# Four graph layers on one core: linear score terms gathered by TensorE, maxima from the table, stream unrolled

### What does this kernel compute?

```python
# layer 0: attention over the edges and one loop per node; H = 4 heads of 64
xl = (x @ Wl).reshape(n, H, 64)
xr = (x @ Wr).reshape(n, H, 64)
msg = xl[src] + xr[dst]
act = where(msg > 0, msg, 0.2 * msg)
e = einsum('ehd,hd->eh', act, att)
m = segment_max(e, dst)
p = exp(e - m[dst])
alpha = p / (segment_sum(p, dst)[dst] + 1e-16)
out = segment_sum(alpha[..., None] * xl[src], dst) @ W_up
# layers 1 to 3: dense matmuls with neighbour sums over the same edges
```

### What was edited?

The linear terms stay in SBUF as two fp32r parts (high and low, eight columns a tile of sources). In the stream, TensorE gathers them with four more matmuls a group, and VectorE copies them behind each head's 64 products, so that the reduction runs over 66 elements and the table holds the whole score. The messages have two PSUM banks and the terms one. The softmax stage takes the maximum alone from the table, and ScalarE reads the table itself. The hardware loops of six groups on SyncE, ScalarE, TensorE and VectorE become straight code with constant addresses; waits on `ready` inside them go, and fewer table entries are loaded into TensorE's registers. The first phase no longer transposes and stores the linear terms, and adds them to the scores of the node loops instead.

```diff
@@ first phase
-            eng.wait_ge(lin_turned, 1)
-            eng.activation(lin_t[:, :], tp[0:HEADS * NT, 0:P], ACT.Copy).then_inc(lin_left, 1)
...
-            eng.transpose(tp[0:HEADS * NT, 0:P], lin[:, :, :].rearrange("p h t -> p (h t)"), ident[:, :]).then_inc(lin_turned, 1)
...
+                step(eng.tensor_reduce(e_relu[:, :], prod[:, :].rearrange("p (h d) -> p h d", h=HEADS), AX.X, ALU.add))
+                eng.wait_ge(lin_ready, i + 1)
+                eng.tensor_tensor(e_self[:, i, :], e_relu[:, :], lin[:, i, :], ALU.add).then_inc(self_ready, 1)
...
+            step(eng.tensor_copy(lin_hl[:, :, 0:HEADS], lin[:, :, :]))
+            step(eng.tensor_tensor(lin_hl[:, :, HEADS:2 * HEADS], lin[:, :, :], lin_hl[:, :, 0:HEADS].bitcast(F32), ALU.subtract))
@@ stream, tiles
-        prod = sb("prod", [P, CH * HID], F32)
+        prod = sb("prod", [P, CH * HEADS, HD + 2], F32)
-        msgs = ps("msgs", [P, 3 * 512])
+        msgs = ps("msgs", [P, 2 * 512])
+        terms = ps("terms", [P, 512])
@@ stream, loads of rows
-            with eng.Fori(0, NG // 3) as j:
-                for r in range(3):
-                    g = 3 * j + r
-                    eng.wait_ge(rows_out, 16)
...
+            for g in range(NG):
+                eng.wait_ge(turned_hots, g + 1)
...
@@ stream, TensorE (the loops of ScalarE and VectorE change likewise)
-                    chunk[0:1, bass.ds(g + 1, 1), :].rearrange("p a w -> p (a w)"), engines=PE_ENGINE,
+                    chunk[0:1, g + 1, 0:n], engines=PE_ENGINE,
...
-                found = numbers(g)
+                found = numbers(g, CH + 1)
...
-                    bank = (2 * u + h) % 3
-                    eng.wait_ge(ready, 1)
+                    bank = h
                     eng.wait_ge(weighed, 2 * g + h + 1)
...
+                    if h == 1:
+                        for c in range(CH):
+                            mm = eng.matmul(terms[:, c * 2 * HEADS:(c + 1) * 2 * HEADS], hot_t[:, k, 2 * c, :],
+                                            lin_hl[:, bass.ds(found[c], 1), :].rearrange("p a n -> p (a n)"),
+                                            start=True, stop=True)
                     mm.then_inc(gathered, 1)
...
-            with eng.Fori(0, LOOPS) as j:
-                for u in range(U):
-                    body(U * j + u, u)
-            for u in range(REST):
-                body(LOOPS * U + u, u)
+            for g in range(NG):
+                body(g, g % U)
@@ stream, VectorE
+                    if h == 1:
+                        eng.tensor_copy(prod[:, :, HD:HD + 2].rearrange("p (c n) k -> p c n k", c=CH),
+                                        terms[:, 0:CH * 2 * HEADS].rearrange("p (c k n) -> p c n k", c=CH, k=2))
                     eng.scalar_tensor_tensor(
-                        out=prod[:, h * 512:(h + 1) * 512].rearrange("p (c d) -> p c d", c=2),
+                        out=prod[:, h * 2 * HEADS:(h + 1) * 2 * HEADS, 0:HD].rearrange("p (c n) d -> p c n d", c=2),
...
-                eng.tensor_reduce(score[:, bass.ds(g * CH * HEADS, CH * HEADS)],
-                                  prod[:, :].rearrange("p (a d) -> p a d", d=HD), AX.X, ALU.add).then_inc(score_ready, 1)
+                eng.tensor_reduce(score[:, g * CH * HEADS:(g + 1) * CH * HEADS],
+                                  prod[:, :, :], AX.X, ALU.add).then_inc(score_ready, 1)
@@ softmax stage, ScalarE and VectorE
-                    eng.activation(prob[:, d, n % LEAD, :], prob[:, d, n % LEAD, :], ACT.Exp, bias=low[:, t, h:h + 1])\
+                    if n >= LEAD:
+                        eng.wait_ge(turned, half(n - LEAD, d) + 1)
+                    eng.activation(prob[:, d, n % LEAD, :], head(t, h), ACT.Exp, bias=low[:, t, h:h + 1])\
...
-                    eng.wait_ge(lin_in, 16)
                     eng.wait_ge(scores_in[t % 4], 16 * (t // 4 + 1))
-                    if n >= LEAD:
-                        eng.wait_ge(turned, half(n - LEAD, d) + 1)
-                    eng.tensor_tensor_reduce(prob[:, d, n % LEAD, :],
-                                             scores[:, t % 4, :].rearrange("p (s h) -> p h s", h=HEADS)[:, h, :],
-                                             lin_b[:, h, :], 1.0, -BIG, ALU.add, ALU.max, top[:, t, h:h + 1]).then_inc(topped, 1)
+                    eng.tensor_reduce(top[:, t, h:h + 1], head(t, h), AX.X, ALU.max).then_inc(topped, 1)
```

More of the change, by code:

```diff
@@ L44, in prepare_phase @@
 def prepare_phase(nc, sem, x, src, dst, edge_weight, rms_w, w_down, wl, wr, att,
-                  edge_tab, base_tab, xlr_tab, lin_tab, s_tab, chunk_tab, routed, cell_row, wide):
+                  edge_tab, base_tab, xlr_tab, s_tab, chunk_tab, routed, cell_row, wide, lin_hl):
     PIECES = 4
@@ L127, in prepare_phase @@
         att_lin = sb("att_lin", [P, HID], F32)
-        lin = sb("lin", [P, HEADS, NT], F32)
-        lin_t = sb("lin_t", [HEADS * NT, P], F32)
+        lin = sb("lin", [P, NT, HEADS], F32)
+        e_relu = sb("e_relu", [P, HEADS], F32)
         tp = ps("tp", [P, D])
@@ L201, in prepare_phase @@
         lin_ready = sem("pr_lin_ready")
-        lin_turned = sem("pr_lin_turned")
-        lin_left = sem("pr_lin_left")
         tabs_out = [sem(f"pr_tabs_out{k}") for k in range(2)]
@@ L247, in _ @@
                 eng.dma_start(cells.rearrange("(p w) -> p w", p=P)[:, 0:HEADS], e_self[:, t, :]).then_inc(last_out, 16)
-            eng.wait_ge(lin_left, 1)
-            eng.dma_start(lin_tab.rearrange("h (t p) -> (h t) p", p=P), lin_t[:, :]).then_inc(last_out, 16)
-            eng.wait_ge(last_out, 32 + 16 * NT)
+            eng.wait_ge(last_out, 16 + 16 * NT)
         @block.gpsimd
@@ L453, in _ @@
                 send(i, 3)
-            eng.wait_ge(lin_ready, NT)
-            eng.transpose(tp[0:HEADS * NT, 0:P], lin[:, :, :].rearrange("p h t -> p (h t)"), ident[:, :]).then_inc(lin_turned, 1)
         @block.vector
@@ L603, in leave @@
                                          op0=ALU.max, op1=ALU.mult).then_inc(self_act, 1)
-                eng.tensor_reduce(lin[:, :, i], prod_l[:, :].rearrange("p (h d) -> p h d", h=HEADS), AX.X, ALU.add)\
+                eng.tensor_reduce(lin[:, i, :], prod_l[:, :].rearrange("p (h d) -> p h d", h=HEADS), AX.X, ALU.add)\
                    .then_inc(lin_ready, 1)
                 eng.wait_ge(self_act, i + 1)
-                eng.tensor_reduce(e_self[:, i, :], prod[:, :].rearrange("p (h d) -> p h d", h=HEADS), AX.X, ALU.add)\
-                   .then_inc(self_ready, 1)
+                step(eng.tensor_reduce(e_relu[:, :], prod[:, :].rearrange("p (h d) -> p h d", h=HEADS), AX.X, ALU.add))
+                eng.wait_ge(lin_ready, i + 1)
+                eng.tensor_tensor(e_self[:, i, :], e_relu[:, :], lin[:, i, :], ALU.add).then_inc(self_ready, 1)
             mean_square(0)
@@ L629, in _, with stream_phase @@
             eng.wait_ge(summed_up, 1)
-def stream_phase(nc, sem, edge_tab, xlr_tab, att, chunk_tab, row_tab, s_tab, adj_tab, wt_tab, lin_tab, ot_tab, carry):
+def stream_phase(nc, sem, edge_tab, xlr_tab, att, chunk_tab, row_tab, s_tab, adj_tab, wt_tab, ot_tab, carry, lin_hl):
     PAIRS = NT // 2
@@ L646, in stream_phase @@
     U = 6
-    LOOPS = NG // U
-    REST = NG - LOOPS * U
     WIN = 36
@@ L681, in stream_phase @@
         adj = both("adj", [P, NT, NPAD], U16)
-        lin_b = both("lin_b", [P, HEADS, NPAD])
         left = both("left", [P, NT, 2, 3 * HD])
@@ L761, in stream_phase @@
         need_ready = sem("sc_need_ready")
-        lin_in = sem("sc_lin_in")
         left_in = sem("sc_left_in")
@@ L783, in half, with head @@
             return 2 * n + d
+        def head(t, h):
+            return scores[:, t % 4, :].rearrange("p (s h) -> p h s", h=HEADS)[:, h, :]
         block = ctx.enter_context(nc.Block())
@@ L796, in _ @@
             eng.wait_ge(rows_out, 16)
-            with eng.Fori(0, NG // 3) as j:
-                for r in range(3):
-                    g = 3 * j + r
-                    eng.wait_ge(rows_out, 16)
[L801 to L804, removed]
+            for g in range(NG):
+                eng.wait_ge(turned_hots, g + 1)
+                eng.dma_start(rows[:, g % 3, :], row_tab[g * CH:(g + 1) * CH, :, :].rearrange("c t e -> (c t e)")
+                              .partition_broadcast(P)).then_inc(rows_in[g % 3], 16)
             heads = xlr_tab.rearrange("(t p) (k n) -> p t k n", p=P, k=2)[:, :, 0, :]\
@@ L832, in _ @@
                 if t >= 4:
-                    eng.wait_ge(topped, half((q - 2) * HEADS + HEADS - 1, d) + 1)
+                    eng.wait_ge(prob_ready, half((q - 2) * HEADS + HEADS - 1, d) + 1)
                 passed = eng.value_load(need[0:1, t:t + 1], min_val=1, max_val=WINDOWS + 1)
@@ L915, in weigh_hots @@
                     a = eng.activation(hot_w[:, k, c, :], hot[:, k, 0, c, :].bitcast(F32), ACT.Copy,
-                                       scale=weight[:, bass.ds(g * CH + c, 1)])
```

(62 more changed lines are left out.)

3 lines of the change are left out of this document (removed).

### What did one profiled run look like?

How to read it: one execution, slowest core, us unless ns; L and a number is a source line. 1 busy time by engine, 2 the same in 40 slices (tenths; PEclk the granted TensorE clock), 3 DMA queues, 4 the chain that set the end, 5 groups by cost and what they waited for, 6 DMA issues and landing times.

```text
span 2430.3 us, 35726 instructions
## 1 busy us (share of the span) xinstructions
PE 2109.8 (87%) x10895; PEld 1736.8 (71%) x10896; DVE 1586.5 (65%) x2519; ACT 821.5 (34%) x1793; POOL 805.3 (33%) x750
## 2 busy tenths in 40 slices
PE   5799967888888858874999999999999999996998
PEld 5177747777777757763888887788788778785876
DVE  7999978888888869984442375312476642454267
ACT  0065546666766643332111122000221111224321
POOL 1588853777777766772000000000000000000000
PEclk9999989999999988986999999999999999998999
DMA  1355422122122267215543355322465653322255
GB/s 52 110 167 162 125 84 69 58 56 56 58 58 58 57 218 281 108 56 182 195 164 124 129 196 189 127 99 96 177 215 210 232 191 127 138 73 81 84 183 176
DMA packets 124839, 317.04 MB, mean 130 GB/s; under 512 B 39412, under 2 KB 46031, under 8 KB 123315
## 3 DMA queue, kind: packets, MB, share of 16 engines
q1 hardware_dynamic: 89843, 260.05, 30.2%
q0 software_dynamic: 33440, 52.83, 7.4%
q10 hardware_dynamic: 1440, 2.62, 0.3%
HBM read 212.30 MB, written 102.95 MB: 130 GB/s over the span
## 4 chain that ended last, share of the span: by engine, by line
PE 45%; DVE 3%; DMA 3%; issue 2%; ACT 1%; SPq 0%; POOL 0%; DVEq 0%; POOLq 0%; ACTq 0%
PE ch_acc L1746 17%; PE ch_acc L1749 17%; PE ch_acc L1748 10%; PE ch_turn L1683 2%; DMA ch_left_in<-x 1%; DMA ch_right_in<-in_L_gnn_W_self_dram 0%; PE ch_turn L1691 0%; DVE ch_right_lo_a L1796 0%; DMA ch_right_in<-in_L_gnn_W_up_dram 0%; ACT ch_right_hi_a L1599 0%; DVE ch_bn_stat L1919 0%; DMA ch_left_in<-x3p 0%; DVE ch_y L1900 0%; DVE ch_y L1897 0%; DVE ch_y L1896 0%
## 5 line engine op out<-in xcount | busy, mean ns | idle before, releaser
L1746 PE MATMUL ch_acc<-ch_right_hi_a,ch_left_hi 128*128 128x512 f32 x1520 | 604.4, 398 | 23.4 <-issue 22.4
L894 POOL DMA_INDIRECT s_tab<-carry,st_pair_i x444 | 529.6, 1193 | 211.2 <-issue 119.4
L1749 PE MATMUL ch_acc<-ch_right_lo_a,ch_left_hi 128*128 128x512 f32 x1520 | 597.7, 393 | 0.0
L1746 PEld LDWEIGHTS ch_acc<-ch_right_hi_a,ch_left_hi 128*128 128x128 f32 x1520 | 289.1, 190 | 85.8 <-issue 25.7
L1749 PEld LDWEIGHTS ch_acc<-ch_right_lo_a,ch_left_hi 128*128 128x128 f32 x1520 | 289.0, 190 | 61.3
L1748 PE MATMUL ch_acc<-ch_right_hi_a,ch_left_lo 128*128 128x512 f32 x820 | 321.8, 392 | 0.0
L1009 PE MATMUL sc_msgs<-sc_xlr_hi,sc_hot_t 128*128 x888 | 230.0, 298 | 61.8 <-issue 47.7
L299 POOL DMA_INDIRECT edge_tab<-pr_record,pr_slot_i x160 | 203.9, 1275 | 119.2 <-issue 119.2
L1009 PEld LDWEIGHTS sc_msgs<-sc_xlr_hi,sc_hot_t 128*128 128x128 f32 x888 | 168.6, 190 | 81.1 <-issue 80.5
L1009 PE MATMUL sc_msgs<-sc_xlr_lo,sc_hot_t 128*128 x888 | 218.6, 282 | 0.0
L1163 DVE SCALAR_TENSOR_TENSOR sc_prod<-sc_msgs,sc_att_b 128x512 f32<-128x512 f32 x222 | 151.6, 688 | 74.4 <-PE sc_msgs L1009 72.3
(11 more groups left out here) (295 smaller groups left out, 3540.0 us busy)
## 6 DMA issues: line engine op xcount, KB each, us to landing
sc_rows<-row_tab SPq DMA_DIRECT2D x111, 256.0 KB, 3.2
s_tab<-pr_empty SPq DMA_DIRECT2D x10, 2560.0 KB
so_scores<-s_tab SPq DMA_DIRECT2D x10, 2560.0 KB, 12.3
x<-ch_y SPq DMA_DIRECT2D x30, 512.0 KB, 3.0
ch_left_in<-x SPq DMA_DIRECT2D x30, 512.0 KB, 4.2
ch_row_in<-x SPq DMA_DIRECT2D x30, 512.0 KB, 5.6
ch_left_n<-adj_tab SPq DMA_DIRECT2D x40, 320.0 KB, 3.6
z<-ch_y SPq DMA_DIRECT2D x20, 512.0 KB, 2.6
```

The lines of the kernel that those rows point to most:

```text
L894: eng.indirect_dma_start(s_tab, bass.IndirectOffsetOnAxis(ap=pair_i[:, c:c + 1], axis=0), score[:, c * HEADS:(c + 1) * HEADS], None).then_ ...
L1746: eng.matmul(here, high, right_hi(n)[:, n0:n0 + 512], start=(k == 0), stop=False, skip_group_check=True)
L1749: mm = eng.matmul(here, high, right_lo(n)[:, n0:n0 + 512], start=False, stop=(k == kt - 1), skip_group_check=True)
```

### How fast was the old version?

| what | us |
|---|---|
| median of the runs | 2434.73 |
| the profiled execution, and its span | 2432.02, 2430.3 |
| first and last weighing of messages (VectorE) | 370.5, 888.4 |
| first and last scatter (GpSimd) | 375.4, 1101.3 |
| first and last load of a piece of the score table | 889.2, 1043.6 |
| first and last combined add and maximum (VectorE) | 899.6, 1081.3 |
| first work of the dense layers | 1113.8 |
| time from a scatter's start to the next's, at the least | 1.26 |
| 111 loads of one-hot rows, issue to landing | 3.2 each |

### What did the forecast say?

The stream, partly bound by TensorE's instruction handling, then 20 softmax units, and GpSimd's scatters were taken to set when the dense layers begin. Gains 20 + 10 + 7, plus 2, less a few, made about 35 us: 2400 us, range 2370 to 2430.

### Faster or slower?

The kernel needs nearly the same time, 0.16% more.

The changed kernel takes 2436.94 us (median of 12 runs, 2432.42 to 2439.3) against 2433.00 us before on the same chips (12 runs, 2428.15 to 2437.52). The ratio is 1.0016, 95% interval 1.0009 to 1.0024: slower by 0.16%, about 4 us. The profiled execution has a span of 2436.3 us; before it was 2430.3.

A forecast was written before the change was run, and what follows sets the result against it.

The forecast's parts named there:

- What paces the stream: In the stream, at 4.67 us a group, TensorE's instruction handling was claimed to be part of what bounds TensorE.
- Constant addresses and fewer register loads should take off some 0.6 us a group: In the stream, simpler TensorE code was to save about 0.6 us a group, the 0.60 us idle before gathers.
- The small matmuls, 0.4 us a group: In the stream, four added small matmuls were to give back about 0.4 us a group on TensorE.
- The copy and the wider reduction, 0.2 us a group on VectorE: In the stream, VectorE's added copy and wider reduction were to give back about 0.2 us a group.
- Two banks cost little: In the stream, two message banks were to cost little, since a gather starts after both halves of the previous group are weighed.
- A maximum alone at 1.5 us: In the softmax stage, a plain maximum was to take 1.5 us where the combined operation takes 2.49, 40 times.
- TensorE then bounds a unit at 8.6 us: In the softmax stage, TensorE's transposes (4.4 us) and sums (about as long) were to bound a unit at 8.6, VectorE having needed 9.1.
- The combined operation holds the scatters back: In the softmax stage, a scatter took 2.58 us beside the combined operation, where many take 0.96; scatters were to become faster.
- Softmax stage and tail, 10 us by faster units and 7 by earlier table pieces: After the stream, faster units were to give 10 us and earlier table pieces 7, the last needed scatter coming some 35 earlier.
- The other side: In the stream, small matmuls and straight code's fetches lengthen a group to 5.2 us, about 2475 us in all; slower 0.11.
- The first phase, 2 us shorter: Before the stream, the first phase was to become 2 us shorter.

### Why the forecast of 2400 us was wrong

The main cause of the result: TensorE's program paces the stream, and the four small matmuls lengthen it by more than the straight code shortens it. Straight code alone took the stream from 517.9 to 486.7 us; the small matmuls put 49.2 us on it (488.3 without them, 537.5 with them). The other 1.6 us are the rest of the change. Sum: -31.2 + 49.2 + 1.6 = +19.6 us, which outweighs the 14.8 us between the stream and the dense layers that were gained.

- **What paces the stream: right.** The forecast had TensorE's instruction handling as part of what bounds a group. With the copy and the wider reduction of VectorE left out of the changed kernel the stream took 536.8 us instead of 537.5; with the small matmuls left out, 488.3.
- **"Constant addresses and fewer register loads should take off some 0.6 us a group": the step that failed.** Straight code alone took off 31.2 us over 111 groups, 0.28 us a group. The forecast had read all of the 0.60 us that weight loads stood idle ahead of a gather, put down to issue, as removable. In the changed kernel 35.9 of 66.7 us are still there. A second gap, ahead of the matmuls that add a group to the count and weight tables, did not shrink at all (60.6 us before, 65.5 after), and it was not instruction handling alone: of the 39.6 us that those matmuls waited before the change, 28.2 ended with ScalarE's weighted one-hots. "issue" says that nothing else is seen to be waited for; it does not say which of the instructions ahead would go.
- **The small matmuls, 0.4 us a group: right, measured 0.44.** They have 8 columns, but their weight loads are 0.11 us apart, as the gather's 0.12 with 256 columns. So a group became 0.18 us longer where it was to become 0.2 us shorter: 40 us of difference over the stream, more than the whole forecast gain of 35.
- **The copy and the wider reduction, 0.2 us a group on VectorE: right in size, but off the path.** The copy takes 190 ns and the reduction grew by 34 ns, but leaving both out moved the stream by 0.7 us. They fill time in which VectorE waits. The forecast named the 0.2 us as given back, yet its own terms, 0.6 less 0.4 less 0.2, come to zero; the net gain of 0.2 us comes out only with VectorE's part left out. With the measured sizes it is 0.28 less 0.44, a loss.
- **Two banks cost little: right.** Alone they left the stream at 518.0 us and the time at 2432.6 against 2432.9.
- **A maximum alone at 1.5 us: wrong, it took 2.45.** The 1.5 was scaled from a reduction that reads neighbouring numbers, while the maximum reads every fourth. Over neighbouring numbers it took 1.48 us. ScalarE's exponential, which now reads the table too, went from 1.36 to 2.62 us for the same reason, which the forecast did not price at all. The Trainium skill, "SBUF — State Buffer", in the section "Door 1: The DMA port swizzle", says that SBUF has 16-byte lines and that an access that crosses to a new one pays a penalty. Every fourth fp32 number is always in a new line, and these two measurements agree with it in direction, with factors 1.66 and 1.93.
- **"TensorE then bounds a unit at 8.6 us": wrong.** A unit is two destination tiles and one head. The forecast took 4.4 us for its 20 transposes from one timeline row. Over that row, from 1059.8 to 1063.8 us, the granted clock was 0.50 (1.2 GHz), after TensorE had stood idle for 10.67 us. At a granted clock of 1.00 (2.4 GHz) the same 20 took 2.35 us, in the kernel before:

```profile
1068.40 2.35 PE L1059 MATMUL so_turn<-st_ident,so_prob 128*128 128x128 f32 x20
```

  and in the changed kernel near 1003 us:

```profile
1002.66 2.35 PE L1046 MATMUL so_turn<-st_ident,so_prob 128*128 128x128 f32 x20
1003.19 0.36 ACT L949 ACTIVATE so_rest<-so_acc 64x256 f32<-64x256 f32 x1
...
1003.25 4.84 DVE L1176 TENSOR_REDUCE so_top<-so_scores 128x1 f32<-128x1280 f32 x2
```

  With the unit's 20 sums at 4.48 us that is 6.8 us of TensorE. The next pair of maxima starts at 1011.20, with VectorE at work all the time between: VectorE bounds a unit there, at 8 us. Letting the maxima and the exponentials read neighbouring numbers shortened the stage by 33.6 us.
- **The combined operation holds the scatters back: right.** With the new softmax stage alone a scatter's mean fell from 1397 to 962 ns and the time from 2435.6 to 2417.6 us. The combined operation reads two tiles in SBUF, the plain maximum reads one. By the Trainium skill, "SBUF — State Buffer", section "Who interferes with whom", a VectorE instruction with two SBUF inputs contends with a GpSimd instruction that reads SBUF, and a plain reduction never does on trn2. The trace agrees: 1397 against 962 ns. It also speaks against the 1280 numbers that the combined operation writes as the cause: in the kernel before, the 25 scatters that ran beside VectorE's multiplication by the counts alone, which writes as many but reads one of its two inputs from PSUM, took 0.95 to 0.96 us, and the 36 beside the combined operation alone 2.2 us on average.
- **Softmax stage and tail, 10 us by faster units and 7 by earlier table pieces: near in size (14.8), wrong in how.** The forecast let the scatters act only through the pieces that they release. In the kernel before they also held the end of the phase: the dense layers began at 1113.8 us, 12.5 us after the start of the last scatter, while the store of the last output was issued at 1100.1 us. With straight code alone and with two banks alone it was the same (1096.9 and 1109.4 us, 1100.8 and 1113.2). In the changed kernel the last scatter starts 41 us earlier, and the dense layers begin 3.0 us after that store. By that distance they could have begun at about 1103 us before the change (an estimate from 1100.1 and 3.0), so some 10.6 of the 14.8 us come from the last scatter being out of the way. The other 4 come from the stage itself: VectorE's idle time ahead of the maxima went from 18.7 to 9.0 us, while the way from the last maximum to the last store grew from 18.8 to 23.5. Hardly any of it is a faster VectorE instruction, and none a TensorE bound. The last piece was loaded 12 us earlier, where 35 were forecast, after a stream that ended 22 us later.
- **The other side, "about 2475 us": right in its direction, not in its cause or size.** It had the small matmuls and the fetching of straight code lengthen a group from 4.67 to 5.2 us. A group took 4.84 us, and straight code shortened it.
- **The first phase, 2 us shorter: wrong.** The first weighing came 2.7 us later (373.2), and with straight code alone it did not (370.6). Which of the first phase's small edits did that was not tried.

The parts also do not add up one by one. Straight code alone gained nothing (2433.0 against 2432.9 us): VectorE then waited 46.5 us ahead of the combined operation, for table pieces of which the slow scatters released the last at 1041.0 us (1043.6 before), and the last scatter, 4.4 us earlier than before, set the start of the dense layers. The new softmax stage alone gained 18 us. Both together, in the changed kernel with the small matmuls taken out, gained 40 us (ratio 0.983). Putting those matmuls in costs 44 us and leaves the 4 us loss.

### What carries over to other kernels?

Where an engine's program paces a loop, count the instructions that are added to it and price each by the step from one to the next in the trace, not by its columns: here four 8-column matmuls cost as much as four 256-column ones. Scale a duration only from a row with the same access pattern. When two chains meet, as a stream and the scatters that release its results do here, shorten the later one first: a part that gains nothing alone can be worth most of its time once the other chain is faster (some 22 of straight code's 31 us here, from the gains of 40 and 18 us). And before a duration is taken from a row, look at the granted clock over it.

### What did the runs show of the hardware?

- TensorE: weight loads of 8-column fp32r matmuls followed each other every 0.11 us, those of 256 columns every 0.12 us, with the granted clock at 1.00 (2.4 GHz) from 600 to 700 us. Without the former the stream was 0.44 us a group shorter.
- VectorE and ScalarE reading every fourth fp32 number in SBUF: 2452 and 2618 ns for 1280 elements a partition, against 1477 and 1354 ns for neighbouring ones.
- TensorE's 20 transposes with their weight loads took 2.35 us at a granted clock of 1.00 and 4.41 us at 0.50, the latter right after 10.67 us without work.
- GpSimd's indirect scatter: 0.96 us where VectorE's plain maximum ran beside it, 2.2 us on average beside the combined operation with two inputs in SBUF. Where the last scatter ended the phase, the next phase began 12.4 to 12.5 us after that scatter's start (three kernels); what that time consists of was not taken apart.
- Straight code of 111 groups in place of loops of six cost nothing that shows: with it alone the instruction queue moved 1.75 MB instead of 1.18 MB, and the stream was 31.2 us shorter. How much of that is the loops, the waits or the register loads was not taken apart.
